# Alternating low parts with routing products on VectorE, starting the last down products on the high part, and moving the logits behind a half step

### What is the reference?

```
x3     = layernorm(x2)
logits = x3 @ gate_w.T                      # 64 experts
rw     = routing weights (sigmoid, 4 of 8 groups, 8 of 64 experts, times 2.5)
routed = sum_e rw[:, e] * ((silu(x3 @ Wg[e].T) * (x3 @ Wu[e].T)) @ Wd[e].T)   # I = 88, H = 128
shared = (silu(x3 @ Sg.T) * (x3 @ Su.T)) @ Sd.T                                # 176 hidden values
out    = x2 + routed + shared
```

### Which lines change?

In GpSimd's loop the first hidden low part of a step goes ahead of the step's weight low parts, and the last chunk's low part is not made there. VectorE makes all 512 columns of the last chunk's low part, and in steps with several chunks due it alternates a low part with a weighing. In the last four down products (`ENDING = 4`) TensorE waits for the high part alone, issues the two matmuls that read it, and waits for the low part ahead of the third. On ScalarE the copy of x3's second half goes ahead of the copy that keeps x2, and on TensorE half step 11 goes ahead of the second half's logits (`SPLIT` is 12).

```
+ENDING = 4
@@ GpSimd
             for e in STEPS:
+                lows = [p for p in due(e, LOW) if p < NC - 1]
+                for p in lows[0:1]:
+                    hidden_low(p)
                 for i in splits_at(e):
                     low_part(i)
-                for p in due(e, LOW):
+                for p in lows[1:]:
                     hidden_low(p)
@@ ScalarE
                 if i == 9:
+                    experts_high(1)
                     keep_x2(1)
-                    experts_high(1)
@@ VectorE
-                tt(h_lo[q % NH][:, HS:TB], h_t[q % NT][:, HS:TB], h_hi[q % NH][:, HS:TB].bitcast(F32), ALU.subtract).then_inc(lov_ready, 1)
+                own = slice(HS if q < NC - 1 else 0, TB)
+                tt(h_lo[q % NH][:, own], h_t[q % NT][:, own], h_hi[q % NH][:, own].bitcast(F32), ALU.subtract).then_inc(lov_ready, 1)
...
-                for p in due(e, LOW):
-                    hidden_low(p)
-                for p in due(e, 0):
-                    (the weighing of chunk p, now the function weighed(p))
+                lows, fresh = due(e, LOW), due(e, 0)
+                for k in range(max(len(lows), len(fresh))):
+                    for p in lows[k:k + 1]:
+                        hidden_low(p)
+                    for p in fresh[k:k + 1]:
+                        weighed(p)
@@ TensorE
             experts_input(1)
-            half_step(10)
+            half_steps(10, SPLIT)
             logits_of(1)
-            half_step(11)
...
                 for p in due(e, DOWN):
-                    pe.wait_ge(lop_ready, p + 1)
-                    pe.wait_ge(lov_ready, p + 1)
-                    three(down_ps[:, :], w_of(2, p), h_hi[p % NH][:, :], h_lo[p % NH][:, :], p == 0, p == NC - 1).then_inc(down_done, 1)
+                    wk, hi, lo = w_of(2, p), h_hi[p % NH][:, :], h_lo[p % NH][:, :]
+                    if p >= NC - ENDING:
+                        pe.wait_ge(hhi_ready, p + 1)
+                    else:
+                        pe.wait_ge(lop_ready, p + 1)
+                        pe.wait_ge(lov_ready, p + 1)
+                    pe.matmul(down_ps[:, :], wk[0], hi, start=p == 0, stop=False)
+                    pe.matmul(down_ps[:, :], wk[1], hi, start=False, stop=False)
+                    if p >= NC - ENDING:
+                        pe.wait_ge(lov_ready, p + 1)
+                        if p < NC - 1:
+                            pe.wait_ge(lop_ready, p + 1)
+                    pe.matmul(down_ps[:, :], wk[0], lo, start=False, stop=p == NC - 1).then_inc(down_done, 1)
```

More of the change, by code:

```diff
@@ L894, in hidden_low, with weighted @@
                     dve.wait_ge(down_done, q - NH + 1)
-                tt(h_lo[q % NH][:, HS:TB], h_t[q % NT][:, HS:TB], h_hi[q % NH][:, HS:TB].bitcast(F32), ALU.subtract).then_inc(lov_ready, 1)
+                own = slice(HS if q < NC - 1 else 0, TB)
+                tt(h_lo[q % NH][:, own], h_t[q % NT][:, own], h_hi[q % NH][:, own].bitcast(F32), ALU.subtract).then_inc(lov_ready, 1)
+            def weighted(p):
+                if p < SPLIT:
+                    dve.wait_ge(half_a, SPLIT + p + 1)
+                else:
+                    dve.wait_ge(a_ready, p - SPLIT + 1)
+                if p >= NT:
+                    dve.wait_ge(lop_ready, p - NT + 1)
+                    dve.wait_ge(lov_ready, p - NT + 1)
+                if p < SC:
+                    dve.tensor_copy(h_t[p % NT], a_t[p % NA]).then_inc(h_ready, 1)
+                else:
+                    dve.wait_ge(rwT_ready, 1)
+                    tt(h_t[p % NT], a_t[p % NA], rw_ps[:, :], ALU.mult).then_inc(h_ready, 1)
             for e in STEPS:
@@ L901, in _ @@
                 take(routing, (e > 0) + (e in TWICE))
-                for p in due(e, LOW):
-                    hidden_low(p)
-                for p in due(e, 0):
[L905 to L916, removed]
+                lows, fresh = due(e, LOW), due(e, 0)
[3 more added lines that the diff above has]
+                    for p in fresh[k:k + 1]:
+                        weighted(p)
                 if late(e):
```

### What did one profiled run look like?

How to read it: one execution, slowest core, us unless ns; L and a number is a source line. 1 busy time by engine, 2 the same in 40 slices (tenths; PEclk the granted TensorE clock), 3 DMA queues, 4 the chain that set the end, 5 groups by cost and what they waited for, 6 DMA issues and landing times.

```text
span 140.9 us, 2592 instructions; the slowest of 8 cores (139.1 to 140.9 us)
## 1 busy us (share of the span) xinstructions
PE 133.5 (95%) x715; PEld 109.8 (78%) x715; DVE 118.1 (84%) x275; ACT 96.4 (68%) x201; POOL 95.9 (68%) x139
## 2 busy tenths in 40 slices
PE   5989999999999899899999999999999999999990
PEld 4656777888998799588878888888888888888850
DVE  2673699779668359969999999999999999999962
ACT  0449894286576965577988885977797689766520
POOL 4449465747696870087669999879878978784340
PEclk9999999999999999999999999999999999999999
DMA  4876703400743430006105425233213000000002
GB/s 86 172 224 157 308 15 110 110 3 19 194 126 112 125 103 0 0 10 189 27 0 137 117 88 149 74 112 111 62 58 112 0 0 0 0 2 5 2 2 74
DMA packets 5633, 11.26 MB, mean 80 GB/s; under 512 B 882, under 2 KB 2418, under 8 KB 5618
## 3 DMA queue, kind: packets, MB, share of 16 engines
q1 hardware_dynamic: 4768, 10.04, 25.5%
q10 hardware_dynamic: 850, 1.05, 2.5%
HBM read 10.82 MB, written 0.26 MB: 79 GB/s over the span
## 4 chain that ended last, share of the span: by engine, by line
PE 72%; DVE 13%; issue 4%; POOL 4%; ACT 3%; POOLq 1%; DVEq 0%; ACTq 0%
PE bank L966 17%; PE bank L968 16%; PE bank L967 16%; PE bank L931 4%; PE bank L977 4%; PE bank L978 4%; DVE arena L748 3%; POOL arena L421 2%; DVE arena L916 2%; PE bank L1071 2%; DVE arena L853 1%; POOL h_lo L431 1%; PE bank L1062 1%; PE bank L1007 1%; ACT L556 1%
## 5 line engine op out<-in xcount | busy, mean ns | idle before, releaser
L369 POOL TENSOR_TENSOR w_lo<-w_stage,w_hi 128x384 fp32r<-128x384 f32 x46 | 47.4, 1042 | 23.5 <-ACT w_hi L463 22.5
L966 PE MATMUL bank<-x_hi,w_hi 128*128 128x512 f32 (+1 forms) x116 | 41.3, 356 | 0.7 <-DVE arena L748 0.7
L968 PE MATMUL bank<-x_lo,w_hi 128*128 128x512 f32 (+1 forms) x116 | 40.1, 345 | 0.0
L967 PE MATMUL bank<-x_hi,w_lo 128*128 128x512 f32 (+1 forms) x116 | 40.0, 345 | 0.0
L599 ACT ACTIVATE h_hi<-arena 128x512 fp32r<-128x512 f32 x46 | 28.6, 633 | 13.7 <-DVE arena L916 11.0
L431 POOL TENSOR_TENSOR h_lo<-arena,h_hi 128x208 fp32r<-128x208 f32 x46 | 31.4, 693 | 7.3 <-ACT h_hi L599 7.1
L916 DVE TENSOR_TENSOR arena<-arena,bank 128x512 f32<-128x512 f32 x44 | 28.7, 675 | 0.0
L895 DVE TENSOR_TENSOR h_lo<-arena,h_hi 128x304 fp32r<-128x304 f32 x46 | 28.2, 637 | 0.3 <-ACT h_hi L599 0.3
L966 PEld LDWEIGHTS bank<-x_hi,w_hi 128*128 128x128 f32 x116 | 21.9, 189 | 4.7 <-issue 1.6
L853 DVE TENSOR_TENSOR arena<-bank,arena 128x512 f32<-128x512 f32 x34 | 23.1, 679 | 1.4 <-PE bank L968 1.4
L968 PEld LDWEIGHTS bank<-x_lo,w_hi 128*128 128x128 f32 x116 | 21.9, 189 | 2.7
(11 more groups left out here) (149 smaller groups left out, 163.8 us busy)
## 6 DMA issues: line engine op xcount, KB each, us to landing
w_stage<-in_wall SPq DMA_DIRECT2D x23, 384.0 KB, 3.8
arena<-in_wc SPq DMA_DIRECT2D x2, 192.0 KB, 6.6
arena<-in_wc ACTq DMA_DIRECT2D x1, 384.0 KB, 8.2
arena<-in_wc ACTq DMA_DIRECT2D x1, 256.0 KB, 7.2
arena<-in_x SPq DMA_DIRECT2D x1, 128.0 KB, 3.3
arena<-in_x ACTq DMA_DIRECT2D x1, 128.0 KB, 3.6
arena<-in_wc ACTq DMA_DIRECT2D x1, 128.0 KB, 6.0
arena<-in_mo SPq DMA_DIRECT2D x2, 64.0 KB, 6.0
```

The source lines that it names most:

```text
L369: pool.tensor_tensor(w_lo[:, at], staged(i), w_hi[:, at].bitcast(F32), ALU.subtract).then_inc(wlo_ready, 1)
L966: pe.matmul(o, wk[0], hi, start=first, stop=False)
L967: pe.matmul(o, wk[1], hi, start=False, stop=False)
L968: return pe.matmul(o, wk[0], lo, start=False, stop=final)
```

### What were the times without the change?

| what | value |
|---|---|
| time, median of 3 runs | 142.57 us (141.93 to 142.61) |
| the profiled execution, its own time | 142.68 us |
| its span, slowest core (all cores) | 140.9 us (139.1 to 140.9) |
| TensorE matmul busy | 133.5 us, 95% |
| VectorE busy | 118.1 us, 84% |
| ScalarE busy | 96.4 us, 68% |
| GpSimd busy | 95.9 us, 68% |
| chain that ended last: TensorE, VectorE, GpSimd, ScalarE | 72%, 13%, 4%, 3% |

### What did the forecast say?

The prediction took TensorE to bound the whole steps, with VectorE, ScalarE and GpSimd holding the end at the last down products. Its sum was 142.57 - 0.46 (end) + 0.05 (orders), logits 0: about 142.15 us, range 141.3 to 142.8.

### Faster or slower?

The kernel now needs 0.76% more time.

The changed kernel takes 143.44 us (median of 4 runs, 143.28 to 143.70) against 142.44 us (4 runs, 141.93 to 142.61): a ratio of 1.0076 with a 95% interval of 1.0049 to 1.0104. It is slower by about 1.0 us. One of the six executions of the last kernel of the experiments took 143.54 us, with one core at a granted clock of 0.985; the ratios leave such an execution out.

What follows compares the result with a forecast made beforehand.

Steps and rivals of the forecast that it cites:

- the one on the orders: VectorE's alternation delays nothing TensorE awaits; GpSimd's new order may lengthen TensorE's 0.33 us wait by about 0.2; end: 0 to 0.2.
- the sum: Whole kernel: 142.57 - 0.46 + 0.05, about 142.15 us.
- lags in the last steps: VectorE lags in the last steps, so little of TensorE's longer wait should reach the end: 0 to 0.2 us.
- the stage of whole steps: Matmul behind matmul, bounded by TensorE until the last down products, where VectorE, ScalarE and GpSimd hold the end.
- The strongest way to slower: GpSimd's low part ahead of weights delays them 0.84 us at two chunks: 1.68 us waiting against 0.46 gained, 143.8 us.
- The end: Last down products: two matmuls run early, the third starts at 136.81 instead of 137.37; 0.56 - 0.10 = 0.46 us gained.
- The logits: Exchange around the logits shortens TensorE's 0.60 us wait, but the time returns as a longer wait for VectorE at 57.84: 0.

Runs made afterwards that it cites:

- the last kernel of the experiments: The changed kernel in both new orders, with GpSimd subtracting only 16 of 384 columns of each weight chunk from chunk 21 on: 141.41 us, ratio 0.9920.

### Why was the prediction wrong?

The prediction gave 142.15 us (141.3 to 142.8), most likely no change over 0.5%, with a small gain, and a chance of 0.09 for slower by more; measured were 143.44 us, 1.0 us slower than before.

**Main cause.** The new orders on VectorE and GpSimd make VectorE's low parts of the hidden values wait more for GpSimd. A low part of 304 columns takes 0.46 us when GpSimd is idle, and up to 1.20 us when it starts just after GpSimd began a weight's low part; the 46 of them took 29.3 us before and 31.2 after, and only 0.2 us of that comes from the last one's additional columns. VectorE has no idle time from about 67 us to its last weighing, so that weighing began 1.84 us later; the shorter end gave 0.66 us back. With both orders put back and all the rest of the change kept, the kernel took 141.71 us, a ratio of 0.995 to before; the orders thus cost about 1.7 us of the changed kernel's 143.44. With both orders new but GpSimd's weight subtractions cut from 384 to 16 columns from chunk 21 on, VectorE's low parts fell from 677 to 590 ns and the kernel took 141.41 us.

**The step that failed** is the one on the orders: "Alternation makes no product that TensorE waits for; in steps with one chunk due the order is as before", with 0 to 0.2 us for both and + 0.05 in the sum. It asked which order feeds TensorE sooner and took each engine's durations as fixed. The profile before had already said otherwise: VectorE's low part averaged 637 ns there, although the timeline had the same instruction at 0.46 us in the last steps. The mean was 1.4 times the shortest member, and the excess was waiting inside the busy time. The prediction also noted that VectorE "lags in the last steps" and drew from it that a delay of TensorE would be hidden; the other half, that any lengthening of VectorE goes in full to the end, was left out. Measured, the orders cost 1.7 us. The prediction also said that TensorE bounds the stage of whole steps; that was so before, but VectorE had no time to spare there either, and after the change TensorE paused four times for VectorE's products.

**The strongest way to slower** named there, a weight's low part delayed on GpSimd, was the wrong one. At the place where TensorE had waited 0.33 us for such a part, GpSimd began it at 72.20 us in both kernels, because the hidden low part fitted into GpSimd's idle time. What GpSimd's new order did was to change who comes first at SBUF: with VectorE's order put back and GpSimd's kept new the kernel took 143.81 us, and from 91 to 126 us all pairs of low parts took about 1.62 us where before every other one took 1.20. In that kernel TensorE's wait for the weight's low part did grow, from 0.33 to 0.68 us, but VectorE went on without idle time past it. With GpSimd's order put back and VectorE's kept new it took 143.63.

**The end** was right in kind and its size too small: 0.46 us in the sum, with some tenths more allowed if VectorE is quicker, and 0.66 found. The 512 columns of VectorE's last low part were put at 0.84 us, GpSimd's time for 208; they took 0.69 with GpSimd out of the way. The 0.84 itself held a wait for VectorE, whose low part had begun 0.04 us earlier: GpSimd's 208 columns take 0.55 us when nothing holds them.

**The logits** came out as forecast: the exchange around them was to shorten one wait and lengthen a later one by as much. In the traces TensorE's wait of 0.60 us shrank to 0.24, two later waits for VectorE grew from 0.7 to 1.1 us together, and VectorE reached its first hidden product of a whole step at 60.68 us against 60.54, with the two kernels 0.17 us apart already where x3 is turned (45.19 against 45.02). No run tested the exchange by itself.

### What carries over to other kernels?

When two engines are both near full, take the order of the second seriously even if the first never waits in the profile; here VectorE had no idle time for some 67 us. Before reordering work on VectorE or GpSimd, compare the shortest and the mean duration of each group: where they differ, line the long ones up with the other engine's timeline, and judge a new order by who is in flight when the instruction starts. Test each reordering of a bundle by itself: the end of this change was worth 0.5%, and either of two harmless-looking orders turned it into a loss.

### What did the runs show of the hardware?

- VectorE and GpSimd wait for each other in these subtractions, whose two inputs lie in SBUF. A low part of VectorE that comes second ends 0.33 to 0.34 us after the GpSimd instruction in flight, so it takes 0.46 to 1.20 us. A hidden low part of GpSimd that comes second ends 0.41 to 0.42 us after VectorE's, so it takes 0.59 to 0.86 us instead of 0.55, and a weight's takes up to 1.26 instead of 1.01.
- A start of 0.01 to 0.03 us earlier or later decides it: pairs of low parts that VectorE began at 95.67 us against GpSimd's 95.70 took 1.20 us, and those begun at 100.23 against 100.22 took 1.62.
- The costs of the two orders don't add: 141.71 us with neither, 143.81 and 143.63 with one of them, 143.44 with both.
